# An LSTM scan on 8 cores: TensorE takes gate bank 0 through both h blocks ahead of bank 1, and VectorE's wait for the renewed h_hat moves ahead of the float32 h

### Which function is being tuned?

```python
xW = jnp.einsum('ntd,dg->ntg', x, Wx) + b
def step(carry, xw_t):
    prev_h, prev_c = carry
    a = xw_t + prev_h @ Wh
    i, f, o = (jax.nn.sigmoid(part) for part in first three quarters of a)   # 256 columns each
    g = jnp.tanh(a[:, 3 * Hdim:])
    next_c = f * prev_c + i * g
    next_h = o * jnp.tanh(next_c)
    return ((next_h, next_c), next_h)
return x + swapaxes(scan(step, (h0, zeros), swapaxes(xW, 0, 1)), 0, 1)
```

### What was edited?

In a step, TensorE's products of bank 0 with the second half of h now stand ahead of the products of bank 1 with the first half. So three matmuls, not six, stand between the wait for half 0 and the wait for half 1. The number of matmuls, and what ends in PSUM, stay the same. On VectorE the wait for `s_hat` (the previous sweep's `h_hat` at this place is renewed) moves from between `full_h` and `delta_h` to ahead of `full_h`.

```diff
                     pe.wait_ge(s_hi[0], t)
                     recur(s, IFG0, 0)
-                    recur(s, IFG1, 0)
                     pe.wait_ge(s_hi[1], t)
                     recur(s, IFG0, 1).then_inc(s_ifg[0], 1)
+                    recur(s, IFG1, 0)
                     recur(s, IFG1, 1).then_inc(s_ifg[1], 1)
                     recur(s, O, 0)
                     recur(s, O, 1).then_inc(s_o, 1)
...
                     else:
+                        if s.hat_needed:
+                            dve.wait_ge(s_hat, s.hat_needed)
                         full_h(s, 0)
                         full_h(s, 1)
-                        if s.hat_needed:
-                            dve.wait_ge(s_hat, s.hat_needed)
                         delta_h(s, 0)
                         delta_h(s, 1)
```

### What does the profiler show before the change?

One profiled execution on the slowest core, in us unless ns is written; L12 is line 12 of the kernel. 1 busy time (PEld: TensorE's weight loads), 2 busy tenths in 40 slices (PEclk: granted clock), 3 DMA queues, 4 the chain that ended last, 5 costly groups with the idle time before them and its releaser, 6 DMA issues.

```text
span 166.1 us, 6534 instructions; the slowest of 8 cores (162.7 to 166.1 us)
## 1 busy us (share of the span) xinstructions
PE 149.8 (90%) x2556; PEld 124.4 (75%) x2558; DVE 115.7 (70%) x585; ACT 93.7 (56%) x448; POOL 18.0 (11%) x35
## 2 busy tenths in 40 slices
PE   6179968889999999998999999999999999999970
PEld 2034635567788777798899999999999999999960
DVE  1149579998998977766855765756766776867775
ACT  3030768777778767756555655565565454454450
POOL 5055140000000000000000000000002112112111
PEclk9957999999999999999999999999999999999998
DMA  3889100000000000000000000000000010100110
GB/s 63 182 194 299 53 0 8 0 4 0 0 4 2 4 0 0 6 4 0 6 4 0 4 4 0 6 6 0 4 4 6 2 67 4 67 2 4 69 47 16
DMA packets 2485, 4.75 MB, mean 29 GB/s; under 512 B 528, under 2 KB 1040, under 8 KB 2448
## 3 DMA queue, kind: packets, MB, share of 16 engines
q1 hardware_dynamic: 2448, 4.27, 9.6%
HBM read 3.22 MB, written 1.05 MB: 26 GB/s over the span
## 4 chain that ended last, share of the span: by engine, by line
PE 60%; DVE 23%; ACT 9%; issue 8%; DVEq 0%
PE psum L618 24%; PE psum L537 17%; PE psum L606 11%; PE psum L530 7%; DVE prod L802 5%; DVE prod L797 4%; ACT tanh_c L475 4%; ACT sig_if L466 4%; DVE delta L763 3%; DVE h_f L752 3%; DVE c L808 2%; DVE xw_coarse L724 2%; PE psum L561 1%; DVE x_lo L729 1%; DVE h_hat L757 1%
## 5 line engine op out<-in xcount | busy, mean ns | idle before, releaser
L618 PE MATMUL psum<-h_hat,wh_hi 128*128 128x64 f16 x880 | 55.9, 193 | 1.2 <-DVE h_hat L757 1.1
L466 ACT ACTIVATE sig_if<-psum 128x128 f32<-128x128 f32 x110 | 30.9, 281 | 36.5 <-PE psum L618 36.2
L797 DVE TENSOR_TENSOR prod<-sig_if,c 128x64 f32<-128x64 f32 x110 | 24.6, 224 | 26.6 <-ACT sig_if L466 26.6
L618 PE MATMUL psum<-h_hat,wh_lo 128*128 128x64 f16 x576 | 42.4, 192 | 0.0
L618 PEld LDWEIGHTS psum<-h_hat,wh_hi 128*128 128x128 f16 x880 | 40.3, 97 | 2.6 <-DVE h_hat L757 2.0
L606 PE MATMUL psum<-xw_hi,eye_scaled 128*128 128x192 f32 (+1 forms) x108 | 34.9, 324 | 0.9 <-ACT tanh_g L468 0.9
L475 ACT ACTIVATE tanh_c<-c 128x64 f32<-128x64 f32 x110 | 22.2, 248 | 17.0 <-DVE c L808 17.0
L618 PEld LDWEIGHTS psum<-h_hat,wh_lo 128*128 128x128 f16 x576 | 31.0, 97 | 0.0
L606 PE MATMUL psum<-xw_lo,eye_scaled 128*128 128x192 f32 (+1 forms) x108 | 29.4, 273 | 0.0
L468 ACT ACTIVATE tanh_g<-psum 128x64 f32<-128x64 f32 x110 | 25.4, 231 | 0.0
L802 DVE TENSOR_TENSOR prod<-sig_if,tanh_g 128x64 f32<-128x64 f32 x110 | 24.1, 219 | 0.0
(11 more groups left out here) (83 smaller groups left out, 164.2 us busy)
## 6 DMA issues: line engine op xcount, KB each, us to landing
wx_raw<-Wx SPq DMA_DIRECT2D x2, 512.0 KB, 7.9
x_sb<-x SPq DMA_DIRECT2D x2, 512.0 KB, 7.9
wh_raw<-Wh SPq DMA_DIRECT2D x4, 256.0 KB, 9.6
y<-y_sb SPq DMA_DIRECT2D x3, 256.0 KB, 2.5
y<-y_sb SPq DMA_DIRECT2D x1, 128.0 KB, 1.9
y<-y_sb SPq DMA_DIRECT2D x2, 64.0 KB, 1.7
eye_sb<-eye SPq DMA_DIRECT2D x1, 64.0 KB, 9.3
bias_sb<-bias SPq DMA_DIRECT2D x1, 4.0 KB, 9.7
```

Source lines behind the costliest of these rows:

```text
L466: nc.scalar.activation(sig_if[:, m].rearrange("p f c -> p (f c)"), gate_psum(s, m)[:, 0:2 * COLS], ACT.Sigmoid, scale=unscale).then_inc(s_ ...
L618: done = nc.tensor.matmul(gate_psum(s, bank)[:, at * COLS:(at + 1) * COLS], weights[:, k, r], state[:, k, first:first + COLS], start=False ...
L797: nc.vector.tensor_tensor(prod[:, m, F], sig_if[:, m, F], c[:, m, state], ALU.mult).then_inc(s_prod[m], 1)
```

### How fast was the old version?

| what | us |
|---|---|
| time, median of 3 runs | 167.6 (167.31 to 167.63) |
| time of the profiled execution | 167.88 |
| its span on the slowest core (spans of the 8: 162.7 to 166.1) | 166.1 |
| busy: TensorE matmuls / weight loads | 149.8 / 124.4 |
| busy: VectorE / ScalarE | 115.7 / 93.7 |

### Did it help?

Faster: a run takes 0.67% less time than it did.

| | before | after |
|---|---|---|
| time, median us | 167.56 (20 runs) | 166.32 (20 runs) |
| ratio, 95% interval | | 0.9933 (0.9915 to 0.9952) |
| profiled execution: time, span of the slowest core | 167.88, 166.1 | 166.26, 164.5 |

The change makes the kernel 0.67% (1.1 us) faster; one disturbed run (176.5 us) is left out of the ratio. The forecast was 166.4 us, in a range of 165.8 to 167.5.

A forecast was written before the change was run, and what follows sets the result against it. The prediction took the loop through delta, bank 0, ScalarE and VectorE to bound the delta steps. A gain of 0.033 us in each of 35 steps summed to 1.2 us, giving 166.4 us, range 165.8 to 167.5.

The forecast's parts named there:

- The loop through bank 0 sets the delta step: Delta steps: the loop through delta, bank 0, ScalarE and VectorE sets the 2.45 us step; TensorE has 0.14 us to spare.
- What remains is the arrival of half 1: TensorE, delta steps: half 1 arrives 0.14 us after half 0, so bank 0 is ready 0.03 us earlier, after a 0.05 us stand.
- All 35 delta steps wait for delta: TensorE waits for h in all 35 delta steps; weight loads lose 5.0 us over them, 0.14 us in each.
- VectorE's moved wait for the renewed `h_hat` adds a few ns a step: VectorE: the moved wait is for a renewal long past and adds at most a few ns a step.
- Coarse steps unchanged: Coarse steps: both halves of h_hat are done before TensorE arrives, which sets the pace; the order is worth nothing.
- strongest way to a slower time: Delta steps: TensorE has nothing to spare, the 0.05 us stand is added in 35 steps, 169.2 us; slower had chance 0.12.

### Why was the prediction right, and where it was not?

The forecast was 166.4 us and the kernel took 166.3, 0.67% less than before. The main cause of the gain is TensorE's order, by which gate bank 0, for which ScalarE waits, is complete 0.04 us earlier in a step: with the order alone changed the kernel took 166.0 us (ratio 0.9931), with VectorE's wait alone moved 167.7 (1.002). The total was right; of its terms some held, two were wrong, and their errors partly cancelled.

- **The loop through bank 0 sets the delta step: right, but for the first of them.** The forecast read from TensorE's waits that delta, bank 0, ScalarE and VectorE form the loop, and that TensorE has time to spare. With eight matmuls ahead of bank 0's second half, where the kernel before has six, every delta step after the first became 0.05 to 0.06 us longer, two matmuls of 28 ns, though TensorE did the same work; with three ahead the step fell from 2.45 to 2.41 us.
- **What remains is the arrival of half 1: right, and a little small in size.** The forecast took 0.14 us between the two halves of delta, a stand of 0.05 us in which TensorE is idle after three matmuls, and 0.033 us of gain. The weight loads for delta grew from 0.52 to 0.57 us, and a step gained 0.04: bank 0's last load began 0.18 us after the first in place of 0.22, and ScalarE started 0.25 to 0.26 us behind it, as before. The arrival of half 1 gave 0.03 of this, and the pace behind the stand 0.01 (the first two loads start 0.015 us apart there, others about 0.03). With a fourth matmul put into the stand the step stayed at 2.41 us. The notes called the Trainium skill say in "TensorE: Matmul & The Clock Gate", section "Step-by-step: what each phase is for", that only weight loads are pulled ahead and matmuls stay in program order. The traces agree: bank 1's products with half 0 could have run in the stand of 0.05 us, and did so only where the program placed one there, which left 0.02.
- **All 35 delta steps wait for delta: wrong for four of them.** The forecast spread 5.0 us of idle time evenly, 0.14 us a step. In the first four delta steps, where the gates have one set of banks, there was none: the loads for delta followed the injection at once. From one of these steps to the next the pace was set by the release of bank 0, for which the next injection waits; there all three matmuls counted, and each of the three steps fell by 0.08 us, 0.25 in all, more than twice the 0.033 forecast. The stretch up to the first of the four gained nothing (6.72 us before and after). In the other 31 steps TensorE had more to spare than the forecast said: the loads for delta began 0.26 us or more after the last pair of loads, where 0.06 is enough.
- **VectorE's moved wait for the renewed `h_hat` adds a few ns a step, as the second delta op waits for the second h anyway: wrong.** Where the wait stood, in 19 steps, it already cost 0.05 us a step: those took 2.50 us, the others 2.45, and with the new order and the wait taken out they took 2.41. The forecast's rows showed a step without it. Moved, it went ahead of an op that starts the moment tanh of c is there, and held it back by 0.07 us (0.36 in place of 0.29 after tanh of c begins); with the new order these steps took 2.47 us with the moved wait and 2.46 with the wait between the ops. A single stop of VectorE came on top, 0.38 us between two ops that are otherwise 0.14 apart; it appeared in both kernels with the moved wait and in none of the others. Together the moved wait took back about 0.5 us of the order's gain in the trace (46.89 to 47.36 us over these 19 steps).
- **Coarse steps unchanged: nearly.** They gave 0.08 us of 44.27.

The sum of the forecast was 35 times 0.033, 1.2 us. The trace has 0.08 + 0.25 + 0.48 + 0.14, 0.95 us from the first gate to the last, and the timed ratio is worth 1.1 us. Against its terms, the 19 steps with the wait gave 0.49 us less than forecast, and the three steps (0.15), the twelve (0.08) and the coarse steps (0.08) gave 0.31 more. These partly offset each other, so that the closeness of the total is in part luck. The forecast's strongest way to a slower time, that TensorE has nothing to spare and the stand of 0.05 us is simply added in 35 steps (169.35 us by these numbers, not the 169.2 it gave), did not come about: the idle time ahead of the loads for delta shrank from 5.0 to 2.9 us while their own time grew by 1.5.

What stays open is why VectorE stopped once for 0.24 us with the moved wait; the profile calls it "issue".

### What carries over to other kernels?

Where a consumer takes results bank by bank, finish the first bank before starting the second, even at the price of a stand, as long as the producer has that time to spare (here 0.2 us against a stand of 0.05); then look at whether the last operand's arrival or the instruction count ahead sets the bank's end, for only one of them pays at a time. Read the chain in one step of each kind, with and without the optional waits, since an average over steps hides those that are bound by something else. A wait that is long satisfied was not free on this loop of short ops (about 0.05 us a step): where the order is certain through other semaphores, leave it out rather than move it.

### What did the runs show of the hardware?

- A wait on VectorE for a semaphore that was long at its value cost about 0.05 us between two ops on the critical path, and 0.07 us ahead of an op that itself waits for another engine: with it the op started 0.36 us after tanh of c began, without it 0.28 to 0.29. (In the kernel before, the renewal that the first of these waits asks for ended at 77.2 us, and the wait came at 114.6.) Another such wait, ahead of each c op in the first step of the last sweep, showed the same in every kernel: the copies that it waits for ended at 122.21 us in the kernel before, the c ops began at 124.01, and the second started 0.19 us after the first in place of 0.135.
- From the start of the load for bank 0's last matmul to ScalarE's first gate there are 0.25 to 0.26 us, with three, four, six or eight matmuls ahead of half 1.
- Start to start, a VectorE op of 128x64 takes about 0.14 us behind the one before, though one lasts 0.22 us; so the two halves of delta come 0.14 us apart.
- From the end of the first delta op to TensorE's first load there is about 0.05 us (96.54 + 0.22 to 96.81). The Trainium skill says in "Perfetto Trace Analysis", section "Per-instruction lifecycle: what the profiler-reported window actually captures", that the profiled window leaves out the wait and the semaphore's way to the other engine. The gap agrees with that.
